# A decoder layer on eight cores: x loaded ahead of the first weights, and the first step reordered

## The chip, the cores and the metric

The kernel runs on the 8 cores of one Trainium2 chip. Each core computes two of the sixteen sequences and nothing passes between the cores. The metric is the device time in microseconds (us) of the slowest core; the profile shows one execution, on that core.

## The reference, cut

One decoder layer on x (16 x 256 x 512, float32): gated attention with L2-normed queries, keys and values and a squared-ReLU score, then cross attention against `ctx`, then a feed-forward layer with 4-bit weights. After each of the three a residual and a layer norm follow. Only the first part is touched:

```python
qg = _split_heads(tokens @ Wqg)
kv = _split_heads(tokens @ Wkv)
queries, gates = (qg[..., :DK], qg[..., DK:])
keys, values = (kv[..., :DK], kv[..., DK:])
queries, keys, values = (l2norm(queries), l2norm(keys), l2norm(values))
sim = jnp.einsum('bhid,bhjd->bhij', queries, keys)
attn = jnp.square(jax.nn.relu(1.0 - r * (1.0 - sim)))
aggr = jnp.einsum('bhij,bhjd->bhid', attn, values)
out = tanh_norm(aggr) * jnp.tanh(jax.nn.silu(gates))
x = _layernorm(x + (out * exp(ls_hws)) @ Wo)
```

## The kernel before

A core holds two sequences (b = 0, 1) of two row tiles (t = 0, 1) of 128 rows each. The 16 heads go in four groups, and (group, sequence) pairs are the eight steps of the attention. Numbers are kept as a float16 high part and a float16 low part, and every product is three matmuls (high x high, high x low, low x high).

**Weights.** A weight arrives by DMA in float32, in stages of 384 KB. Stage n is one 128-row slice `kt` of `w_qg` (n even; queries and gates) or of `w_kv` (n odd; keys and values). ScalarE (ACT) makes the high part (`split_weights`, L553), VectorE (DVE) the low part (L770). Stages 0 to 7 are the first head group, 8 to 10 belong to the second; all eleven are split ahead of step 0 by lists that are written out by hand. A slot is loaded anew when its low part is made: SyncE (SP) waits for the count `s_wlo` before loads 8 and on.

**x.** A row tile of x is transposed by four TensorE (PE) matmuls against an identity (`transpose_x`, L331) into a PSUM bank. ACT copies the high part out (`x_high`, L615) and DVE makes the low part (`x_low`, L776).

**First step.** `project_first(kt)` (L342) runs 18 matmuls for each of the four `kt`: three kinds (0: queries and keys, 1: values, 2: gates), two row tiles, three passes. Kind 2 reads only what `w_qg` brings, kinds 0 and 1 (columns of both or of `w_kv`) need the stage of `w_kv` too. Before, every `project_first(kt)` waits at its head for both stages. After the first one, PE broadcasts a small vector (L538) for which ACT waits before stage 4. Between `project_first(2)` and `(3)`, PE transposes x tile (1, 0), inside `(3)` tile (1, 1).

Step 0 on ACT: the copy of the bank and its squares (`chunk`, L564 and L572) for kinds 0 and 1, then Silu and Tanh of the gates (L579, L581). On DVE: sums of squares (`sum_squares`, L793 and L796), the scaling and splitting (`norm`; for queries and keys L810, L813, L815, for values L807), and the copy of transposed queries and keys (`copy_qkT`, L782). GpSimd (POOL) raises the sums to the power -1/2 (L717, L720) between `sum_squares` and `norm`. PE then goes on with step 1's projections (L367), the transposes of the normed rows (L386) and the scores (L398), whose result ACT takes (L587, L592).

Each engine works through its own list in order, and semaphores join the lists; no scheduler moves anything.

Of the kernel before, what the change touches and what calls it, by code (L numbers as in the profile page):

```python
# [21 lines left out]
P = 128  # L22
# [63 lines left out]
def attention_phase(nc, mem, xs, ident, ident16, x, w_qg, w_kv, w_o, ls_iaw, ls_hws, fw):  # L86
# [11 lines left out]
    TT = T // P  # L98
# [14 lines left out]
    def sem(name):  # L113
        return mem.sem("a_" + name)
# [5 lines left out]
    STAGES, FIRST = 4, 8  # L120
# [68 lines left out]
    s_wlo = sem("w_low")  # L189
# [41 lines left out]
    s_vre = sem("variance_guarded")  # L231
    s_rst = sem("row_rsqrt")
    s_x1 = sem("x1_ready")

# [58 lines left out]
    def sync(sp, asides):  # L295
        def load_x(b):
            sp.dma_start(xs[:, b], x[b].rearrange("(t p) d -> p t d", p=P)).then_inc(s_xin[b], 16)

        def load_weights(first, last):
            for n, (kind, i, kt, m) in list(enumerate(ALL_STAGES))[first:last]:  # L300

                if n >= FIRST:
                    sp.wait_ge(s_wlo, n - (FIRST if n < FIRST + STAGES else STAGES) + 1)
                if kind == "wo":
                    src, dst = w_o[i * DV:(i + 1) * DV, :], slots[slot_of(n)][:, 0:D]
                else:
                    src = (w_qg, w_kv)[m][kt * P:(kt + 1) * P, i * HG * HC:(i + 1) * HG * HC]
                    dst = slots[slot_of(n)]
                sp.dma_start(dst, src).then_inc(s_stage[slot_of(n)], 16)

        load_weights(0, 2)
        load_x(0)
        load_weights(2, 4)
        sp.dma_start(ls[:, 0:H], ls_iaw.rearrange("(a h) -> a h", a=1)).then_inc(s_ls, 16)
        sp.dma_start(ls[:, H:2 * H], ls_hws.rearrange("(a h) -> a h", a=1)).then_inc(s_ls, 16)
        load_weights(4, FIRST)
        load_x(1)
        fw.load_scales(sp)
        at = FIRST
        for s, aside in enumerate(asides):  # L320

            last = min(sum(len(part) for part in SPLITS[:s + 1]) + STAGES - 1, len(ALL_STAGES))
            load_weights(at, last)
            aside()
            at = last
        load_weights(at, len(ALL_STAGES))

    def tensor(pe):
# [4 lines left out]
            ins.then_inc(s_xtr, 1)  # L333

        def project_first(kt):
            pe.wait_ge(s_wlo, STAGE_NO["w", 0, kt, 1] + 1)
            for kind in range(3):
                for t in range(TT):
                    if kt == 0 and kind == 0:
                        pe.wait_ge(s_xT, t + 1)  # L340
                    for n, (a, c) in enumerate(PASSES):
                        ins = nc.tensor.matmul(first[kind][t][:], xT[a][:, kt, t * P:(t + 1) * P],  # L342
                                               w[0][:, c, kt, kind * 512:(kind + 1) * 512],
                                               start=(kt == 0 and n == 0), stop=(kt == KT - 1 and n == 2))
                    if kt == KT - 1:
                        ins.then_inc(s_pp, 1)
                if kt == KT - 1 and kind == 1:
                    pe.wait_ge(s_xT, TT + 1)
                    transpose_x(1, 1)
# [181 lines left out]
        pe.wait_ge(fw.s_id, 1)  # L531
        pe.wait_ge(s_xin[0], 16)
        transpose_x(0, 0)
        transpose_x(0, 1)
        project_first(0)
        pe.wait_ge(s_cst, 1)
# [11 lines left out]
    def scalar(act):  # L548
# [70 lines left out]
        def step(s, gap=no_gap):  # L619
            a, u = s - 1, s - 2  # L620
            if s == 0:
                x_high(1, 0)
                chunk(0, 0, 0)
                chunk(0, 0, 1)
                x_high(1, 1)
                chunk(0, 1, 0)
                chunk(0, 1, 1)
                gates(0, 0)
                chunk(1, 0, 0)
                chunk(1, 0, 1)  # L630
                gates(0, 1)
                fw.copy_scales(act, mem.banks[6])
                split_weights(0, [0, 1])
                return
# [54 lines left out]
            aggregate_tanh(a, 0)  # L689
            aggregate_tanh(a, 1)  # L690

        split_weights(-1, range(2), BEFORE)
        x_high(0, 0)
        x_high(0, 1)
        split_weights(-1, range(2, 4), BEFORE)
        act.wait_ge(s_lsb, 1)
        nc.scalar.activation(els[:], lsb, ACT.Exp).then_inc(s_els, 1)
        split_weights(-1, range(4, BEFORE), BEFORE)
        act.wait_ge(s_cch, 4)
        return step, tail  # L700

    def gpsimd(pool):
# [62 lines left out]
    def vector(dve):  # L765
# [112 lines left out]
        def step(s, gap=no_gap):  # L878
            a, u = s - 1, s - 2
            proj, attend, out = s < S, 0 <= a < S, u >= 0  # L880
            if s == 0:
                x_low(1, 0)
                sum_squares(0, 0)
                sum_squares(0, 1)
                x_low(1, 1)
                norm(0, 0)
                norm(0, 1)
                sum_squares(0, 2)
                sum_squares(0, 3)
                copy_qkT(0, 0)  # L890
                sum_squares(1, 0)
                norm(0, 2)
                norm(0, 3)
                sum_squares(1, 1)
                norm(1, 0)
                copy_qkT(0, 1)
                norm(1, 1)
                return
            if s == 1:
# [119 lines left out]
            gap(8)  # L1019
            layernorm(1)  # L1020

        split_weights(-1, range(2), BEFORE)
        x_low(0, 0)
        x_low(0, 1)
        split_weights(-1, range(2, 6), BEFORE)

        dve.wait_ge(s_els, 1)
        nc.vector.tensor_scalar(els1[:], els[:, 0:H], 1.0, None, ALU.add).then_inc(s_cch, 1)
# [6 lines left out]
        nc.vector.tensor_scalar(c_qk[:, :, 0, :], r_in[:].rearrange("p (g h) -> p g h", g=NG), WS, None,  # L1035
                                ALU.mult).then_inc(s_cch, 1)
        dve.wait_ge(s_cch, 4)
        split_weights(-1, range(6, BEFORE), BEFORE)

        return step, tail  # L1040

# [1291 lines left out]
```

## Time and profile before

| | |
|---|---|
| time, median of 3 runs | 457.69 us (457.57 to 457.83) |
| profiled execution | 455.97 us, of which the span of the slowest core is 454.2 us |
| spans of the 8 cores | 447.5 to 454.2 us |
| PE, DVE, ACT, POOL busy | 88%, 79%, 62%, 51% of the span |

The span runs from the first to the last instruction. The matmuls of a busy PE overlap, so its busy share is not a share of its peak. What a change at the start is worth is read from the order in which the engines wait for one another there, and from which of those waits the work behind hangs on.

### The profile page before, as it was taken

Reading aid. Unit: us, or ns where it says so; the run is one execution under the profiler, and the core shown is the slowest. Engines: PE = TensorE matmul, PEld = TensorE weight load, DVE = VectorE, ACT = ScalarE, POOL = GpSimd, SP = SyncE. Lnnn points to the kernel's source line nnn. Section 1 sums busy time; section 2 is a strip of 40 time slices with the busy share of each in tenths; the row PEclk is TensorE's granted clock in tenths of the full one; section 3 lists DMA queues with packets and bytes.
Section 4 is the critical chain, followed back from the end, with each engine's and each line's share of the span. In section 5 each row is a group of like instructions: output and inputs, shape, how many; then the busy total and the mean of one; then the engine's idle time right before and its main releaser. Section 6 shows DMA issues by size and latency. Waiting matters only on the chain.

```text
span 454.2 us, 7211 instructions; the slowest of 8 cores (447.5 to 454.2 us)
## 1 busy us (share of the span) xinstructions
PE 401.9 (88%) x2388; PEld 216.6 (48%) x2388; DVE 360.6 (79%) x740; ACT 280.3 (62%) x609; POOL 232.4 (51%) x265
## 2 busy tenths in 40 slices
PE   1999999999899799999996789868988999999782
PEld 1454654545465355554663333322444556656440
DVE  1589799888888877875899879907999687877994
ACT  2575987584686564737272258535768797657551
POOL 9335353544534344445444046423756896557762
PEclk9999999999999999999999999988999999999997
DMA  8960432543605212105001000160000000000001
GB/s 194 309 161 1 104 95 61 149 116 71 160 19 170 61 46 80 27 0 128 1 12 51 9 0 14 52 181 17 2 0 0 2 0 1 3 0 1 24 26 46
DMA packets 15665, 27.18 MB, mean 60 GB/s; under 512 B 2824, under 2 KB 7304, under 8 KB 15500
## 3 DMA queue, kind: packets, MB, share of 16 engines
q1 hardware_dynamic: 15628, 26.72, 21.7%
q8 instruction: 19, 0.31, 0.3%
q14 instruction: 18, 0.15, 0.1%
HBM read 22.50 MB, written 1.05 MB: 52 GB/s over the span
## 4 chain that ended last, share of the span: by engine, by line
PE 42%; DVE 29%; ACT 9%; issue 6%; POOL 5%; DMA 4%; SPq 4%; POOLq 0%; ACTq 0%; DVEq 0%
PE bank L367 13%; PE bank L450 6%; PE bank L342 4%; PE bank L415 3%; PE bank L1832 3%; SPq L1368 3%; DVE r_w L770 3%; PE bank L1447 2%; DVE c_mx L1630 2%; DMA r_out<-in_down_packed 2%; DMA xs<-in_x 2%; PE bank L1845 2%; PE bank L1403 2%; POOL a_rno L717 2%; DVE r_wo L770 1%
## 5 line engine op out<-in xcount | busy, mean ns | idle before, releaser
L367 PE MATMUL bank<-r_w,r_x_parts 128*128 128x512 f16 x504 | 115.9, 379 | 2.2 <-DVE r_w L770 2.2
L717 POOL TENSOR_TENSOR a_rno<-a_ssq,a_neg_half 128x8 f32<-128x8 f32 (+1 forms) x32 | 48.1, 1504 | 67.1 <-DVE a_ssq L796 66.7
L367 PEld LDWEIGHTS bank<-r_w,r_x_parts 128*128 128x128 f16 x504 | 47.4, 98 | 54.8 <-DVE r_w L770 3.2
L1600 POOL TENSOR_TENSOR r_v<-r_scores,r_v 128x512 f16<-128x512 f32 x32 | 39.3, 1232 | 54.7 <-ACT r_scores L1523 54.4
L1630 DVE TENSOR_REDUCE c_mx<-bank 128x1 f32<-128x512 f32 x64 | 42.8, 681 | 11.5 <-PE bank L1403 11.3
L1832 PE MATMUL bank<-r_ctx,r_w 128*128 128x256 f16 x352 | 45.7, 272 | 6.4 <-DVE r_wo L2016 4.9
L450 PE MATMUL bank<-r_wo,r_out_t 128*128 128x512 f16 x192 | 43.8, 379 | 1.5 <-DVE r_out_t L787 1.4
L1523 ACT ACTIVATE r_scores<-bank 128x512 f32<-128x512 f32 x64 | 37.9, 597 | 10.0 <-PE bank L1424 9.7
L1832 PEld LDWEIGHTS bank<-r_ctx,r_w 128*128 128x128 f16 x352 | 32.6, 98 | 23.4 <-issue 11.4
L770 DVE SCALAR_TENSOR_TENSOR r_w<-r_stage,r_w 128x256 f16<-128x256 f32 (+1 forms) x56 | 31.3, 614 | 8.8 <-ACT r_w L553 8.7
L724 POOL TENSOR_TENSOR a_ari<-a_ass,a_neg_half 128x4 f32<-128x4 f32 x16 | 19.4, 1215 | 29.6 <-DVE a_ass L823 29.6
L1447 PE MATMUL bank<-r_scores,c_vT 128*128 128x512 f32 x64 | 32.7, 591 | 0.0
L415 PE MATMUL bank<-r_v,r_scores 128*128 128x128 f32 x256 | 31.8, 277 | 0.4 <-ACT r_scores L592 0.4
L415 PEld LDWEIGHTS bank<-r_v,r_scores 128*128 128x128 f32 x256 | 30.3, 192 | 1.9 <-ACT r_scores L592 0.8
L732 POOL TENSOR_TENSOR r_gate<-r_gate,a_acc 128x512 f32<-128x512 f32 x16 | 17.9, 1118 | 25.9 <-DVE a_acc L836 25.9
L1522 ACT ACTIVATE r_v<-bank 128x512 f16<-128x512 f32 x32 | 19.0, 595 | 18.4 <-PE bank L1424 18.2
L553 ACT ACTIVATE r_w<-r_stage 128x256 f16<-128x256 f32 (+1 forms) x56 | 25.7, 537 | 7.4 <-DMA r_stage<-in_w_qg 3.7
L450 PEld LDWEIGHTS bank<-r_wo,r_out_t 128*128 128x128 f16 x192 | 18.5, 98 | 24.0 <-DVE r_out_t L787 2.5
L564 ACT ACTIVATE r_raw<-bank 128x512 f32<-128x512 f32 x30 | 18.3, 611 | 18.6 <-DVE r_qk L815 13.9
L793 DVE TENSOR_REDUCE a_ssq<-r_squares 128x8 f32<-128x512 f32 (+1 forms) x32 | 21.8, 680 | 6.5 <-ACT r_squares L572 6.4
L2016 DVE SCALAR_TENSOR_TENSOR r_wo<-bank,gu_scale,r_wo 128x256 f32<-128x256 f32 x44 | 19.6, 475 | 6.5 <-ACT r_wo L1887 6.0
L2016 DVE SCALAR_TENSOR_TENSOR r_stage<-bank,gu_scale,r_stage 128x256 f32<-128x256 f32 x43 | 19.4, 477 | 6.6 <-ACT r_stage L1887 6.0
(179 smaller groups left out, 865.0 us busy)
## 6 DMA issues: line engine op xcount, KB each, us to landing
r_stage<-in_w_qg SPq DMA_DIRECT2D x14, 384.0 KB, 4.2
r_stage<-in_w_kv SPq DMA_DIRECT2D x14, 384.0 KB, 4.7
r_stage<-in_w_o SPq DMA_DIRECT2D x16, 256.0 KB, 2.9
r_stacks<-r_ctx SPq DMA_DIRECT2D x48, 32.0 KB, 1.9
r_stage<-in_gate_up_packed SPq DMA_DIRECT2D x2, 704.0 KB, 8.6
r_wo<-in_down_scales SPq DMA_DIRECT2D x1, 1408.0 KB, 13.0
xs<-in_x SPq DMA_DIRECT2D x2, 512.0 KB, 11.4
r_ctx<-in_ctx SPq DMA_DIRECT2D x4, 256.0 KB, 5.9
```

What stands on the lines that cost most here:

```text
L367: ins = nc.tensor.matmul(pp[t][:], xT[a][:, kt, b * T + t * P:b * T + (t + 1) * P], w[k % 2][:, c, kt, kind * 512:(kind + 1) * 512], start ...
L415: ins = nc.tensor.matmul(value_bank(a, pair)[:, it, e, :], att[:, pair, e, jt * T + it * P:jt * T + (it + 1) * P], v_n[:, a % 2, jt, h * D ...
L450: ins = nc.tensor.matmul(y[t][:], oT[:, op, h, t * P:(t + 1) * P], wo[k % 2][:, wp, h, :], start=(begins and h == 0 and n == 0), stop=(END ...
L553: ins = nc.scalar.activation(dst[HI], src, ACT.Copy, scale=WS)
L717: nc.gpsimd.tensor_tensor(r, ssq[:, j, 0:heads], neg_half[:, 0:heads], ALU.pow).then_inc(s_pow, 1)
L770: ins = nc.vector.scalar_tensor_tensor(out=dst[LO], in0=src, scalar=WS, in1=dst[HI], op0=ALU.mult, op1=ALU.subtract)
L1447: ins = nc.tensor.matmul(bank[:], vT[:, u, lt - LTS, h, :], wgt[:, h % 2, lt, :], start=first, stop=last)
L1523: nc.scalar.activation(wgt[:, h % 2, lt, :], scoreT[j % 2][:], ACT.Exp, scale=SCALE).then_inc(s_exp, 1)
L1600: nc.gpsimd.tensor_tensor(w_lo[:, n % W_RING, :], wgt[:, h % 2, lt, :], w_hi[:, n % W_RING, :], ALU.subtract).then_inc(s_wlo, 1)
L1630: nc.vector.tensor_reduce(mx[:, u % 2, j:j + 1], score[j % 2][:], AXX, ALU.max, negate=True).then_inc(s_mx, 1)
L1832: ins = nc.tensor.matmul(bank[:, e * TB:(e + 1) * TB], fw.w_gu[:, h, g, j * P:(j + 1) * P], xT[:, c, g, b * TB:(b + 1) * TB], start=(c == ...
L2016: nc.vector.scalar_tensor_tensor(out=half, in0=z_bank(m)[:, TB:2 * TB], scalar=fw.gu_scale[:, h, n % J, g:g + 1], in1=half, op0=ALU.mult, ...
```

## The change

Four edits. x of sequence 0 is loaded first, as two loads of 256 KB (one for each row tile, each with its own semaphore), then the weight stages 0 to 3. The first `project_first` runs the gates first, and these wait for stage 0 alone; each kind now has its own wait. ACT and DVE split x tiles (0, 0) and (0, 1) ahead of stage 0, and x tile (1, 0) ahead of stages 8 to 10 instead of behind them. In step 0, DVE does `sum_squares(0, 2)` between the two `norm`s of the queries and keys, and the second `copy_qkT` ahead of `norm(1, 0)`.

```diff
-        load_weights(0, 2)
-        load_x(0)
-        load_weights(2, 4)
+        for t in range(TT):
+            sp.dma_start(xs[:, 0, t], x[0, t * P:(t + 1) * P]).then_inc((s_xin[0], s_xin_rest)[t], 16)
+        load_weights(0, 4)
...
         def project_first(kt):
-            pe.wait_ge(s_wlo, STAGE_NO["w", 0, kt, 1] + 1)
-            for kind in range(3):
+
+            for kind in ((2, 0, 1) if kt == 0 else range(3)):
+                pe.wait_ge(s_wlo, STAGE_NO["w", 0, kt, 0 if kt == 0 and kind == 2 else 1] + 1)
...
         transpose_x(0, 0)
+        pe.wait_ge(s_xin_rest, 16)
         transpose_x(0, 1)
...
-        split_weights(-1, range(2), BEFORE)
         x_high(0, 0)
         x_high(0, 1)
-        split_weights(-1, range(2, 4), BEFORE)
+        split_weights(-1, range(4), BEFORE)
         act.wait_ge(s_lsb, 1)
         nc.scalar.activation(els[:], lsb, ACT.Exp).then_inc(s_els, 1)
-        split_weights(-1, range(4, BEFORE), BEFORE)
+        split_weights(-1, range(4, FIRST), BEFORE)
         act.wait_ge(s_cch, 4)
+        x_high(1, 0)
+        split_weights(-1, range(FIRST, BEFORE), BEFORE)
...
                 norm(0, 0)
+                sum_squares(0, 2)
                 norm(0, 1)
-                sum_squares(0, 2)
                 sum_squares(0, 3)
...
                 sum_squares(1, 1)
+                copy_qkT(0, 1)
                 norm(1, 0)
-                copy_qkT(0, 1)
                 norm(1, 1)
```

DVE's lists ahead of step 0 change as ACT's do (`x_low` for `x_high`).

PE, the first projections before (banks 0 and 1 are kind 0, 2 and 3 kind 1, 4 and 5 kind 2; `r_x_parts` is the split x):

```order
L331 MATMUL bank5<-ident,xs 128x128 x4
L342 MATMUL bank0<-r_w0,r_x_parts 128x512 x3
L342 MATMUL bank1<-r_w0,r_x_parts 128x512 x3
L342 MATMUL bank2<-r_w0,r_x_parts 128x512 x3
L342 MATMUL bank3<-r_w0,r_x_parts 128x512 x3
L342 MATMUL bank4<-r_w0,r_x_parts 128x512 x3
L342 MATMUL bank5<-r_w0,r_x_parts 128x512 x3
L538 MATMUL bank6<-r_out 128x32
```

And now:

```order
L332 MATMUL bank5<-ident,xs 128x128 x4
L344 MATMUL bank4<-r_w0,r_x_parts 128x512 x3
L344 MATMUL bank5<-r_w0,r_x_parts 128x512 x3
L344 MATMUL bank0<-r_w0,r_x_parts 128x512 x3
L344 MATMUL bank1<-r_w0,r_x_parts 128x512 x3
L344 MATMUL bank2<-r_w0,r_x_parts 128x512 x3
L344 MATMUL bank3<-r_w0,r_x_parts 128x512 x3
L541 MATMUL bank6<-r_out 128x32
```

The two banks of the gates moved to the front; nothing else moved on PE.

ACT ahead of step 0, before (`r_w1` are stages 8 to 10, two pieces each; the row `r_x_parts` is x tile (1, 0); `r_raw` is the first copy of step 0):

```order
L553 ACTIVATE r_w0<-r_gate 128x512
L553 ACTIVATE r_w1<-r_stage 128x256 [waits a_stage_loaded0]
L553 ACTIVATE r_w1<-r_stage 128x512
L553 ACTIVATE r_w1<-r_stage 128x256 [waits a_stage_loaded1]
L553 ACTIVATE r_w1<-r_stage 128x512
L553 ACTIVATE r_w1<-r_stage 128x256 [waits a_stage_loaded2]
L553 ACTIVATE r_w1<-r_stage 128x512
L615 ACTIVATE r_x_parts<-bank7 128x4x128 [waits a_x_transposed,a_constant_chain]
L564 ACTIVATE r_raw<-bank0 128x512 [waits a_chunk_projected]
```

And now:

```order
L556 ACTIVATE r_w0<-r_gate 128x512
L618 ACTIVATE r_x_parts<-bank7 128x4x128 [waits a_x_transposed,a_constant_chain]
L556 ACTIVATE r_w1<-r_stage 128x256 [waits a_stage_loaded0]
L556 ACTIVATE r_w1<-r_stage 128x512
L556 ACTIVATE r_w1<-r_stage 128x256 [waits a_stage_loaded1]
L556 ACTIVATE r_w1<-r_stage 128x512
L556 ACTIVATE r_w1<-r_stage 128x256 [waits a_stage_loaded2]
L556 ACTIVATE r_w1<-r_stage 128x512
L567 ACTIVATE r_raw<-bank0 128x512 [waits a_chunk_projected]
```

The wait for PE's transposes of x tile (1, 0) now stands ahead of the three stages, which stood ahead of it.

## Rows read from the trace of the kernel before

**Rows 1.** Cores: span and mean granted clock of each core.

```profile
core 1: 452.9 us, clock 0.983
...
core 6: 454.2 us, clock 0.987
```

**Rows 2.** Chain of work that ended last, by time: start us, us, what.

```profile
1.63 8.32 DMA xs<-in_x
...
37.63 0.69 DVE r_scores L782
...
47.83 1.65 ACT r_w L553 x4
```

**Rows 3.** Busy by stretch: stretch, us, PE, PEld, DVE, ACT, POOL (instructions), clock, DMA.

```profile
12.00:44.00 32.00, 30.89 (x175) 14.90 (x176) 24.99 (x54) 20.45 (x43) 14.13 (x16) 1.00 0.53 161
44.00:120.00 76.00, 71.30 (x481) 40.44 (x478) 66.69 (x138) 54.27 (x123) 33.31 (x34) 1.00 0.37 100
```

**Rows 4.** Timeline of core 6: start us, us, engine, line, what [idle before].

```profile
6.45 0.68 SPq L297 DMA_DIRECT2D xs<-in_x  x1
...
8.00 0.94 ACT L553 ACTIVATE r_w<-r_stage 128x256 f16<-128x256 f32 x2 [2.01 <-DMA r_stage<-in_w_kv]
...
8.96 1.03 DVE L770 SCALAR_TENSOR_TENSOR r_w<-r_stage,r_w 128x256 f16<-128x256 f32 x2 [1.92 <-ACT r_w L553]
...
10.09 1.94 PE L331 MATMUL bank<-ident,xs 128*128 128x128 f32 x8 [10.09 <-DMA xs<-in_x]
...
12.68 5.58 PE L342 MATMUL bank<-r_w,r_x_parts 128*128 128x512 f16 x18 [0.65 <-DVE r_x_parts L776]
...
13.52 1.96 DVE L770 SCALAR_TENSOR_TENSOR r_w<-r_stage,r_w 128x256 f16<-128x256 f32 x4
...
18.53 6.65 PE L342 MATMUL bank<-r_w,r_x_parts 128*128 128x512 f16 x30
```

**Rows 5.** Timeline of core 1, the same start.

```profile
8.64 0.93 ACT L553 ACTIVATE r_w<-r_stage 128x256 f16<-128x256 f32 x2 [1.94 <-DMA r_stage<-in_w_kv]
10.47 1.94 PE L331 MATMUL bank<-ident,xs 128*128 128x128 f32 x8 [10.47 <-DMA xs<-in_x]
...
13.06 4.56 PE L342 MATMUL bank<-r_w,r_x_parts 128*128 128x512 f16 x18 [0.65 <-DVE r_x_parts L776]
```

**Rows 6.** Timeline of core 0: its first 18 projections.

```profile
11.24 6.16 PE L342 MATMUL bank<-r_w,r_x_parts 128*128 128x512 f16 x18 [0.65 <-DVE r_x_parts L776]
```

**Rows 7.** Page, DMA issues: what, queue, count, KB each, us to landing.

```profile
r_stage<-in_w_o SPq DMA_DIRECT2D x16, 256.0 KB, 2.9
...
xs<-in_x SPq DMA_DIRECT2D x2, 512.0 KB, 11.4
```

**Rows 8.** Timeline of core 6, from x tile (1, 0) to the first copy_qkT.

```profile
22.03 2.82 ACT L553 ACTIVATE r_w<-r_stage 128x256 f16<-128x256 f32 x6
...
26.31 0.60 PE L331 MATMUL bank<-ident,xs 128*128 128x128 f32 x4
...
27.01 0.60 ACT L615 ACTIVATE r_x_parts<-bank 128x512 f16<-128x512 f32 x1 [2.16 <-PE bank L331]
...
27.59 0.60 ACT L564 ACTIVATE r_raw<-bank 128x512 f32<-128x512 f32 x1
...
28.71 0.69 DVE L793 TENSOR_REDUCE a_ssq<-r_squares 128x8 f32<-128x512 f32 x1 [0.38 <-ACT r_squares L572]
...
31.74 0.69 DVE L810 TENSOR_TENSOR r_raw<-r_raw,a_rno 128x512 f32<-128x512 f32 x1 [0.45 <-POOL a_rno L720]
...
37.01 0.17 DVE L796 TENSOR_SCALAR a_ssq<-a_ssq 128x4 f32<-128x4 f32 x1
...
37.63 0.69 DVE L782 COPY r_scores<-bank 128x1024 f16<-128x1024 f16 x1 [0.45 <-PE bank L386]
...
43.12 0.60 ACT L564 ACTIVATE r_raw<-bank 128x512 f32<-128x512 f32 x1 [2.69 <-DVE r_qk L815]
44.55 1.26 ACT L587 ACTIVATE r_scores<-bank,a_bias 128x512 f32<-128x512 f32 x2 [0.35 <-PE bank L398]
```

More of the change, by code:

```diff
@@ L233, in attention_phase @@
     s_x1 = sem("x1_ready")
+    s_xin_rest = sem("x_rest_loaded")
     PROJECTING = 10
@@ L335, in project_first @@
         def project_first(kt):
-            pe.wait_ge(s_wlo, STAGE_NO["w", 0, kt, 1] + 1)
-            for kind in range(3):
+            for kind in ((2, 0, 1) if kt == 0 else range(3)):
+                pe.wait_ge(s_wlo, STAGE_NO["w", 0, kt, 0 if kt == 0 and kind == 2 else 1] + 1)
                 for t in range(TT):
-                    if kt == 0 and kind == 0:
+                    if kt == 0 and kind == 2:
                         pe.wait_ge(s_xT, t + 1)
@@ L621, in step @@
             if s == 0:
-                x_high(1, 0)
                 chunk(0, 0, 0)
@@ L881, in step @@
             if s == 0:
-                x_low(1, 0)
                 sum_squares(0, 0)
@@ L1020, in tail @@
             layernorm(1)
-        split_weights(-1, range(2), BEFORE)
         x_low(0, 0)
         x_low(0, 1)
-        split_weights(-1, range(2, 6), BEFORE)
+        split_weights(-1, range(6), BEFORE)
         dve.wait_ge(s_els, 1)
@@ L1037, in vector @@
         dve.wait_ge(s_cch, 4)
-        split_weights(-1, range(6, BEFORE), BEFORE)
+        split_weights(-1, range(6, FIRST), BEFORE)
+        x_low(1, 0)
+        split_weights(-1, range(FIRST, BEFORE), BEFORE)
         return step, tail
```

## The prediction

> **What bounds the kernel now.** I read the views from coarse to fine. First the cores: the slowest, core 6, has 454.2 us, and core 1, one of three just under it, 452.9 [rows 1]. So what happens to both kinds of core counts. Then the chain of waits. It begins with the load of x, 8.32 us from 1.63 on, runs over PE, and at 37.63 it passes to DVE (`copy_qkT`), later to ACT's weight splits [rows 2]. The busy table by stretch says how close this handover is: from 12 to 44 us PE is busy 30.89 of 32 us, from 44 to 120 us 71.30 of 76, and DVE 66.69 of 76 [rows 3]. Two engines run nearly level, so moving one of them earlier is worth only what the other allows.
>
> Then the timeline of the start. PE's first transpose waits for x until 10.09; the first projection begins at 12.68, behind the split of x [rows 4]. From there PE has no long wait, so its whole lead can be carried back to this point. The last view is the timeline around x tile (1, 0): ACT is idle for 2.16 us ahead of `x_high(1, 0)`, with stages 8 to 10 already behind it, and DVE waits for PE only 0.45 us before `copy_qkT` [rows 8]. In the kernel before, that idle time is where stages 8 to 10 are hidden.
>
> **Part 1, the loads and the gates first.** In core 6 the stage of `w_kv` (768 KB loaded by then) was taken by ACT at 8.00 and x (1280 KB) by PE at 10.09, so they landed at about 7.95 and 10.0. With x in front, stage 0 is complete after 512 + 384 = 896 KB, a quarter of the way between: about 8.45. From there ACT's high part is 0.94 us, DVE's low part 1.03, with 0.2 for semaphores: the gates can start at 10.64 instead of 12.68, 2.04 us earlier [rows 4]. Bounds: the 896 KB lie between the two landings, so the start lies between 10.1 and 12.2. The split of x leaves the path: x lands in front of everything. Stage 1 (1280 KB, as late as x before, 10.0) is split by 12.2, and the six matmuls of the gates cover the time from 10.64 to about 13. Splitting the load of x adds one issue on SP, which is free since the loads queue behind one another anyway.
>
> In core 1 the same two landings were 8.58 and 10.41 [rows 5], which gives 9.04 for stage 0 and a start at 11.23 instead of 13.06: 1.83 earlier.
>
> **Part 2, the pace of the first matmuls.** Once PE is warm, 30 projections take 6.65 us, 0.222 each, so 18 would take 4.0 [rows 4]. The first 18 took 5.58 in core 6, 4.56 in core 1 and 6.16 in core 0 [rows 4 to 6]: the first of them run at the lower of the two clocks (1.2 against 2.4 GHz), for a time that differs by core, and cost 0.6 to 2.2 us more. The table of stretches prints a granted clock of 1.00 there, so only the durations show it. When the clock rises after the change no row can tell; I take 5.5 us for the 18 on every core, the middle, with 4.56 and 6.16 as ends. Core 6 then gains 2.04 + 0.08 = 2.1 us up to the transposes of x tile (1, 0); core 1, which had been lucky with its clock, ends its 18 at 16.73 against 17.62 and gains only 0.9. Nothing stops PE on the way: stages 2 and 3 were split by 15.48 [rows 4], 0.7 before they are wanted at about 16.2, and the second load of x, issued at 6.45, took 2 x 11.4 - 8.3 = 14.5 us [rows 4, 7] and is there at 21, while PE now comes for it at 26.31 - 2.1 = 24.2 [rows 8]. The other direction is bounded by the same row: PE cannot be more than about 3 us earlier, since stage 3 would not be split.
>
> Here the Trainium skill has a figure that is larger than the rows. Its page "TensorE: Matmul & The Clock Gate" (Part 1) says that one and the same kernel showed 6, 11 or 14 cold matmuls from run to run. At the difference of the two paces that would be an estimated 1.3 to 2.9 us instead of 0.6 to 2.2, and with its middle PE's gain, by that page, would be 0.7 us smaller and my time 0.7 higher; the rows decide, and I stay with 5.5.
>
> **Part 3, x tile (1, 0) ahead of stages 8 to 10.** This is the part that costs. Count from T, the start of PE's transposes of x tile (1, 0), at 26.31 before [rows 8]. Before, `x_high(1, 0)` began at T + 0.70, the first copy of step 0 at T + 1.28, `sum_squares(0, 0)` at T + 2.40 and `norm(0, 0)`, behind POOL, at T + 5.43. From `norm(0, 0)` to the end of `sum_squares(0, 3)` (37.18) DVE worked 5.44 us without a break, and then waited 0.45 us for PE; `copy_qkT(0, 0)` began at T + 11.32.
>
> Now three stages stand between `x_high(1, 0)` and the first copy. On ACT they take 2.5 to 2.8 us (2.82 in the row with its gaps); on DVE three times 0.98 (1.96 for two stages in rows 4), 2.9. ACT's first stage is ready at T + 1.28 + 0.94 = T + 2.2, so DVE's three end at T + 5.1, and `sum_squares(0, 0)`, whose squares come at about T + 4.9, begins there: 2.7 us later than before, counted from T. The way over POOL stays 3.03 us: `norm(0, 0)` at T + 8.1. Then the same 5.44 us of DVE: `copy_qkT(0, 0)` at T + 13.55, with PE's transposes long ready. Against T + 11.32 that is 2.2 us more; the 0.45 us of waiting on PE is used up in it. Further on, `norm(1, 0)` moves behind the second `copy_qkT` (0.69), and ACT's next copy, which had waited 2.69 us for it at 43.12, falls that much further back; a wait of 0.35 for the scores at 44.55 goes in return [rows 8]. ACT thus loses 2.5, DVE 2.2. I take 2.4 us. The new wait on ACT has these queued behind it: stages 8 to 10, the whole of step 0, and through the slots' count also SP's loads 12 to 14, which have over 15 us of room, as their splits come at 47.83 and later [rows 2].
>
> The earlier `sum_squares(0, 2)` only exchanges two neighbours on DVE; ACT's squares that wait for it come sooner, but PE then waits for `norm(0, 1)`. I cost it at nothing; its ends are 0.8 us either way, one such reduction with its neighbour.
>
> **The sum.** Core 6: -2.1 + 2.4 = +0.3, span 454.5. Core 1: -0.9 + 2.4 = +1.5, span 454.4. Two more cores stand near core 1, each with its own moment at which the clock rises (0.8 us either way), and the slowest of several near-equal ones lies above their middle; I add 0.3. The span goes from 454.2 to 454.8, the profiled execution from 455.97 to 456.6, and with the median 1.72 above that execution, the forecast is 457.7 + 0.6 = **458.3 us**. About 0.2% (0.9 us) is what a measurement of this kernel can tell from no change, so by sign this is "the same", near its upper edge. As ends of this case alone: 457.2 to 459.4.
>
> **Rival 1, PE's lead carries through (faster).** If step 1 and what follows hang on PE and not on DVE and ACT, the 2.1 us arrive in full: 457.7 - 2.1 + 0.3 = 455.9. For it: PE is the fuller engine (94% from 44 to 120 us [rows 3]), and stages 8 to 10 are not needed before step 2, so they might slip into gaps. Against it: the chain leaves PE at 37.63, DVE has only 0.45 us to spare there, and both lists are in order, so the three stages can't be passed. It decides if T falls to 23.5 or less, or the DVE time between T and `copy_qkT` grows by less than 1 us. Chance 27%.
>
> **Rival 2, the first weights come no earlier (slower).** Stage 0 is now third in the queue. If the loads of x cost the queue more than their bytes, stage 0 lands where x landed, at 10.0, the gates begin at 12.2, and PE gains 0.5 instead of 2.0 while the 2.4 us of part 3 stay: +1.9, 459.6 us. A late rise of the clock (6.16 instead of 5.5) does the same with 0.7 us. It decides from a gain at T of under 1.2 us. For it: the first loads come at no even pace: the 512 KB of x took 2 us after the 768 KB ahead of it, which were there only at 7.95. Against it: sixteen loads of 256 KB took 2.9 us each from issue to landing [rows 7], so small loads as such are not slow here. Chance 26%.
>
> The skill's page "DMA: Bandwidth & Descriptors" (Rules for kernel authors) speaks against the split: it asks for at least 1 MiB in a DMA and for small transfers to be joined into one, and gives a fixed cost of about 2 us a DMA, fitted on another issuing path. If that fixed cost came on top once, an estimate by that page is a start of the gates at 12.6, which is this rival; by the row of 2.9 us it does not.
>
> **How the numbers follow.** Forecast 47%, rival 1 27%, rival 2 26%. Faster by over 0.2% (under 456.8): nearly all of rival 1, 27%. Slower by over 0.2% (over 458.6): a good third of the forecast's case and most of rival 2, 39%. Within: 34%. The range takes in rival 1's middle and rival 2's middle with half its spread: 455.9 to 460.0.
>
> **What would show it.** In the profile after: PE's first gates at 10 to 11 and not behind x; PE's transposes of tile (1, 0) at about 24 (core 6's kind) with ACT idle before them for over 4 us; the first copy of step 0 at T + 3.8; the first `copy_qkT` at T + 13.5 with no wait for PE; `norm(1, 0)` ending later than 43.0; PE waiting longer than before in step 1. The prediction is wrong if `copy_qkT(0, 0)` comes at T + 12.5 or less, or if DVE's lateness at 44 us does not show again at 60 us.

## The result and the profile after

The changed kernel takes 459.18 us (median of 21 runs, before 457.57 beside it); the ratio is **1.0052 [1.0029, 1.0075]**. The ratio compares the means of the fast runs, 19 on each side, as a few runs on either side fell in a slower state of the chip. By it the change costs about 2.4 us, by the two medians 1.6, where +0.6 was forecast. The profiled execution took 463.87 us, 462.1 of them the span of core 7; it is the longest of the 19. The median core of a run stands at 452.98 us on average; in the runs of before beside the experiments it stands at 450.5. So it is not one unlucky core that got slower, but all of them, by about as much as the mean time.

The cores after (core 7 the slowest; core 6 was it before):

```profile
core 0: 460.0 us, clock 0.973
core 1: 452.2 us, clock 0.985
...
core 6: 453.2 us, clock 0.980
core 7: 462.1 us, clock 0.969
```

The timeline of core 6 after, PE only, to lay beside [rows 4, 8] of the same core:

```profile
4.26 1.94 PE L332 MATMUL bank<-ident,xs 128*128 128x128 f32 x8 [4.26 <-DMA xs<-in_x]
9.99 6.47 PE L344 MATMUL bank<-r_w,r_x_parts 128*128 128x512 f16 x18 [3.79 <-DVE r_w L773]
...
24.51 0.60 PE L332 MATMUL bank<-ident,xs 128*128 128x128 f32 x4
...
41.83 0.83 PE L400 MATMUL bank<-r_scores 64*128 64x256 f16 x12
44.80 4.45 PE L369 MATMUL bank<-r_w,r_x_parts 128*128 128x512 f16 x12 [2.13 <-ACT r_squares L575]
```

x is there at 4.26 instead of 10.09. The gates begin at 9.99 and wait for their weights, no longer for x. T, the transposes of x tile (1, 0), comes at 24.51 instead of 26.31. Up to here PE is ahead by 1.8 us. Later comes one wait of 2.13 us for ACT, and the 12 matmuls behind it take 4.45 us; the same 12 take 2.75 elsewhere in this timeline.

ACT in the same core:

```profile
25.21 0.60 ACT L618 ACTIVATE r_x_parts<-bank 128x512 f16<-128x512 f32 x1 [4.88 <-PE bank L332]
25.71 2.58 ACT L556 ACTIVATE r_w<-r_stage 128x256 f16<-128x256 f32 x6
28.19 0.58 ACT L567 ACTIVATE r_raw<-bank 128x512 f32<-128x512 f32 x1
...
43.66 0.60 ACT L567 ACTIVATE r_raw<-bank 128x512 f32<-128x512 f32 x1 [3.29 <-DVE r_qk L818]
```

And DVE:

```profile
26.67 2.90 DVE L773 SCALAR_TENSOR_TENSOR r_w<-r_stage,r_w 128x256 f16<-128x256 f32 x6
29.48 0.68 DVE L796 TENSOR_REDUCE a_ssq<-r_squares 128x8 f32<-128x512 f32 x1
...
32.51 0.69 DVE L813 TENSOR_TENSOR r_raw<-r_raw,a_rno 128x512 f32<-128x512 f32 x1 [0.75 <-POOL a_rno L723]
...
37.68 0.68 DVE L785 COPY r_scores<-bank 128x1024 f16<-128x1024 f16 x1
...
41.10 0.68 DVE L785 COPY r_scores<-bank 128x1024 f16<-128x1024 f16 x1
41.70 0.68 DVE L813 TENSOR_TENSOR r_raw<-r_raw,a_rno 128x512 f32<-128x512 f32 x1
...
42.87 0.69 DVE L818 TENSOR_TENSOR r_qk<-r_raw,r_qk 128x512 f16<-128x512 f32 x1
```

ACT is idle for 4.88 us ahead of x tile (1, 0) (2.16 before, [rows 8]); the three stages follow it in 2.58 us on ACT and 2.90 on DVE, and step 0 on both engines is late by most of that, counted from T. The first `copy_qkT` (37.68) no longer waits for PE. `norm(1, 0)` runs from 41.70 to 43.56, behind the second `copy_qkT` at 41.10; ACT's copy that needs it starts at 43.66 after 3.29 us of waiting, and PE waits for what ACT does next.

Busy by stretch in core 6 after; the clock is the last column but two, and [rows 3] has 1.00 in both long stretches:

```profile
12.00:44.00 32.00, 30.46 (x176) 14.51 (x174) 23.37 (x52) 18.37 (x40) 14.65 (x16) 1.00 0.51 161
44.00:47.00 3.00, 2.20 (x8) 0.89 (x9) 2.90 (x7) 3.00 (x7) 0.58 (x1) 0.77 0.01 3
47.00:50.00 3.00, 3.00 (x19) 1.14 (x18) 1.12 (x3) 2.56 (x6) 1.74 (x3) 0.66 0.46 133
44.00:120.00 76.00, 71.03 (x464) 39.95 (x465) 65.39 (x136) 55.10 (x124) 31.62 (x33) 0.98 0.35 100
```

The granted clock fell to one half (1.2 of 2.4 GHz) for 3.4 us, from 45.6 on in this core. All eight cores of this run show such a piece, beginning between 43.6 and 47.5 us; no core of before has one between 20 and 100 us.

**The measure for the rest.** The time of the slowest core also carries what happens far behind the change, so the runs are compared at four places, medians over the eight cores of the profiled execution: the start of the first projection, the time of the first 18 (up to the start of the matmul behind them), T, the way from T to the 400th matmul (about 77 us), and the 1300th matmul (about 219 us). The extra matmuls of some runs are not counted in. "Median core" is the span of a run's median core, averaged over the runs. Some expectations count the time at a place 0.24 us higher than this table, from another zero.

| kernel | first | 18 take | T | T to 400th | 1300th | median core | ratio to before |
|---|---|---|---|---|---|---|---|
| before | 12.47 | 5.60 | 25.88 | 50.45 | 218.5 | 450.5 | |
| after | 10.07 | 6.42 | 24.74 | 53.67 | 220.6 | 453.0 | 1.0052 [1.0029, 1.0075] |
| e1 | 9.61 | 6.19 | 23.71 | 50.50 | 216.4 | 448.5 | 0.9992 [0.9959, 1.0026] |
| e2 | 9.96 | 6.29 | 24.35 | 50.46 | 217.0 | 449.5 | 0.9982 [0.9943, 1.0021] |
| e3 | 11.75 | 5.25 | 25.22 | 52.80 | 220.2 | 453.0 | 1.0055 [1.0016, 1.0094] |
| e4 | 9.79 | 6.16 | 23.92 | 52.33 | 218.4 | 451.9 | 1.0034 [0.9989, 1.0079] |
| e5 | 9.63 | 6.26 | 23.97 | 50.50 | 216.6 | 448.7 | 1.0015 [0.9982, 1.0049] |
| e6 | 9.98 | 4.46 | 22.55 | 51.45 | 216.2 | 448.3 | 1.0010 [0.9971, 1.0049] |
| e7 | 11.31 | 6.00 | 25.78 | 50.48 | 218.4 | 450.6 | one run |
| e8 | 9.80 | 5.76 | 23.58 | 52.79 | 218.5 | 452.9 | 1.0026 [0.9993, 1.0059] |
| e9 | 9.67 | 5.77 | 23.84 | 50.49 | 216.5 | 448.1 | one run |
| e10 | 11.90 | 5.76 | 25.40 | 50.45 | 218.0 | 451.3 | 1.0034 [1.0002, 1.0066] |
| e11 | 10.05 | 5.85 | 23.98 | 50.48 | 216.6 | 449.2 | 0.9980 [0.9938, 1.0023] |
| e12 | 9.75 | 6.16 | 24.22 | 53.68 | 220.0 | 452.7 | 1.0026 [0.9992, 1.0060] |

Read down the column from T to the 400th matmul: the values fall into groups (50.5; 51.5; 52.3; 52.8; 53.7), and which part of the change is in a kernel decides the group. After arrives at T 1.14 us earlier than before and needs 3.22 more from there; the difference, 2.1 us, is still there at the 1300th matmul, and the median core is 2.5 later.

The columns are not equally firm. Up to T three of the kernels have the same instructions (before, e3, e10), and their T runs from 25.2 to 25.9. Eight others have the changed start unaltered (after, e1, e2, e4, e5, e8, e11, e12), and theirs runs from 23.6 to 24.7. So a difference of under 1 us at T between two single profiles shows nothing; over the groups the change gains 1.4 us there, and the pair above has the latest T of either group. The way from T to the 400th matmul repeats within 0.1 us in each group.

### The profile page after: what moved, and what is told of

The parts are those of the page before. It is cut to its first block, busy times and chain, and to the rows that moved or that the text cites. A ratio compares the mean times of both kernels' runs of the same rounds, so it can differ in the third digit from the quotient of the medians.

```text
span 462.1 us, 7212 instructions; the slowest of 8 cores (449.5 to 462.1 us)
## 1 busy us (share of the span) xinstructions
PE 411.1 (89%) x2388; PEld 218.7 (47%) x2388; DVE 360.5 (78%) x740; ACT 280.5 (61%) x609; POOL 232.6 (50%) x265
## 4 chain that ended last, share of the span: by engine, by line
PE 43%; DVE 30%; ACT 8%; issue 6%; POOL 5%; DMA 4%; SPq 4%; POOLq 0%; ACTq 0%; DVEq 0%
PE bank L369 13%; PE bank L452 7%; PE bank L417 4%; DVE r_w L773 4%; PE bank L1835 3%; PE bank L344 3%; SPq L1371 3%; DMA r_out<-in_down_packed 2%; PE bank L1450 2%; DVE c_mx L1633 2%; POOL a_rno L720 2%; PE bank L1406 2%; PE bank L1848 2%; DVE a_ssq L796 2%; DMA r_stage<-in_w_qg 2%
## 5 line engine op out<-in xcount | busy, mean ns | idle before, releaser
L369 PE MATMUL bank<-r_w,r_x_parts 128*128 128x512 f16 x504 | 117.3, 382 | 3.8 <-ACT r_squares L575 2.1
L452 PE MATMUL bank<-r_wo,r_out_t 128*128 128x512 f16 x192 | 46.3, 394 | 1.5 <-DVE r_out_t L790 1.4
```

The costliest lines, as they stand in the source:

```text
L369: ins = nc.tensor.matmul(pp[t][:], xT[a][:, kt, b * T + t * P:b * T + (t + 1) * P], w[k % 2][:, c, kt, kind * 512:(kind + 1) * 512], start ...
L452: ins = nc.tensor.matmul(y[t][:], oT[:, op, h, t * P:(t + 1) * P], wo[k % 2][:, wp, h, :], start=(begins and h == 0 and n == 0), stop=(END ...
```

## The experiments

**e1, the three late stages put back.** The changed kernel, with stages 8 to 10 again ahead of x tile (1, 0):

```diff
 # ACT
-        split_weights(-1, range(4, FIRST), BEFORE)
+        split_weights(-1, range(4, BEFORE), BEFORE)
         act.wait_ge(s_cch, 4)
         x_high(1, 0)
-        split_weights(-1, range(FIRST, BEFORE), BEFORE)
 # DVE
-        split_weights(-1, range(6, FIRST), BEFORE)
+        split_weights(-1, range(6, BEFORE), BEFORE)
         x_low(1, 0)
-        split_weights(-1, range(FIRST, BEFORE), BEFORE)
```

> The changed kernel with x tile (1, 0) again behind stages 8 to 10 on ACT and DVE; all else as changed. My theory (the three stages behind the wait for x tile (1, 0) make ACT and DVE late, PE then waits 2.1 us in one piece at about 44 us, and its clock falls): PE's transposes of tile (1, 0) stay at about 24.7, the first copy_qkT comes at 11.3 us after them instead of 13.2, no wait of 2 us and no fall of the clock near 46 us; step 2's first projections about 3 us earlier than in the changed kernel (near 54 instead of 57) and 1 us earlier than before; the time about 1 us under that of before, ratio 0.998. Rival (the late loads of stages 8 to 10 are what delays x tile (1, 0)): its split comes only behind them, PE stalls at tile (1, 1), and the time is that of the changed kernel or worse, ratio 1.004 or more.

From T to the 400th matmul 50.50 us, as before (50.45): the move of the three stages is the whole loss, and PE's lead of 2.2 us at T reaches the 1300th matmul undiminished. In PE's timeline (core 2) the wait behind the scores is short and the 12 matmuls run at full pace:

```profile
41.72 2.77 PE L369 MATMUL bank<-r_w,r_x_parts 128*128 128x512 f16 x12 [0.78 <-ACT r_squares L575]
```

The median core gains 2.0 us. The time shows no gain: 0.9992, with an interval that covers the expected 0.998 and 1. That gap is taken up under e10.

**e2, loads and gates alone.** The kernel before with x ahead, the gates first, and the splits of x (0, 0) and (0, 1) ahead of stage 0; step 0 as before.

```diff
-        load_weights(0, 2)
-        load_x(0)
-        load_weights(2, 4)
+        for t in range(TT):
+            sp.dma_start(xs[:, 0, t], x[0, t * P:(t + 1) * P]).then_inc((s_xin[0], s_xin_rest)[t], 16)
+        load_weights(0, 4)
...
+            for kind in ((2, 0, 1) if kt == 0 else range(3)):
```

> The same as the run with the splits put back, and step 0 on DVE again in the order of before (both norms, then both sums of squares; norm(1, 0) ahead of the second copy_qkT), so that only the loads, the gates first and the split order of stages 0 to 3 are left of the change. My theory: the step-0 order is worth little, within 0.5 us of the run with the splits put back; it should be a little better there, as norm(1, 0) frees ACT's copy 0.7 us sooner: ratio 0.997. Rival (the step-0 order is what lets PE keep its lead): 1 us or more slower than the run with the splits put back.

50.46 us from T on, as in e1. The new order of step 0 is thus worth nothing where the stages stand in their old place. The expected ratio of 0.997 lies in the interval, and so does 1.

**e3, the late stages alone.** The kernel before with x tile (1, 0) ahead of stages 8 to 10 on both engines, nothing else.

```diff
 # ACT (and the same on DVE with x_low and range(6, ...))
-        split_weights(-1, range(4, BEFORE), BEFORE)
+        split_weights(-1, range(4, FIRST), BEFORE)
+        x_high(1, 0)
+        split_weights(-1, range(FIRST, BEFORE), BEFORE)
...
-                x_high(1, 0)
```

> The kernel before with one part of the change: x tile (1, 0) ahead of stages 8 to 10. My theory: PE's transposes of tile (1, 0) stay at about 25.9; copy_qkT comes at 13.2 us after them instead of 11.3; PE waits 2 us or more in one piece at about 45 us, the clock falls there, and step 2 begins 3 to 4 us later than before; time +3 us, ratio 1.007. Rival (PE's lead is what exposes the wait, so without it the three stages cost little): +1 us or less.

It costs 2.35 us from T on (52.80 against 50.45) and is slower by 0.55%, where 0.7% was expected. That confirms the place of the loss. But no core's clock falls between 20 and 100 us, against what I held likely after seeing the changed kernel. In PE's timeline (core 5) the lateness comes as two waits:

```profile
38.33 2.76 PE L367 MATMUL bank<-r_w,r_x_parts 128*128 128x512 f16 x12 [1.85 <-ACT r_squares L572]
...
44.91 0.83 PE L398 MATMUL bank<-r_scores 64*128 64x256 f16 x12 [0.78 <-DVE r_scores L783]
45.67 2.76 PE L367 MATMUL bank<-r_w,r_x_parts 128*128 128x512 f16 x12
```

The granted clock of the stretch that holds the second one (same core):

```profile
44.00:47.00 3.00, 2.22 (x20) 1.13 (x20) 2.93 (x6) 2.30 (x5) 0.30 (x1) 1.00 0.01 3
```

**e4, the wait filled.** The changed kernel with eight extra matmuls in PE's long wait; nothing reads their result.

```diff
+            pe.wait_ge(fw.s_scl, 1)
+            for _ in range(8):
+                nc.tensor.matmul(mem.banks[6][:], ident16[:], w[0][:, HI, 0, 0:512], start=True, stop=True)
```

> The changed kernel with 8 extra matmuls of 512 columns on PE (into bank 6, never read) in the wait behind the first scores; they take 1.7 us of the 2.13 us. My theory (the fall of the clock is part of the cost): no fall near 46 us, the 12 matmuls behind the wait take 2.75 us instead of 4.08, the wait still ends at the same squares, and from step 2 on all is about 0.8 us earlier than in the changed kernel; ratio to before 1.002 to 1.003. Rival (only ACT's and DVE's lateness counts, PE has slack behind it): the clock stays up and step 2 onward is not earlier, ratio as the changed kernel's, 1.004 to 1.005.

PE's timeline (core 0):

```profile
42.43 1.90 PE L470 MATMUL bank<-r_w,ident 128*128 128x512 f16 x8
44.63 2.76 PE L369 MATMUL bank<-r_w,r_x_parts 128*128 128x512 f16 x12 [0.30 <-ACT r_squares L578]
```

Counted from T, the 12 matmuls begin no earlier (T + 20.3 in both kernels, on every core), but take 2.76 instead of 4.45; the clock stays at 1.00 on all cores, and T to the 400th matmul falls from 53.67 to 52.33. So of the 3.2 us that the change loses behind T, **1.3 are the fall of the clock and 1.9 the lateness of ACT and DVE**. In the time this can't be seen (1.0034, its interval covers 1 and after's value).

**e5**, the kernel of e1 again beside another set of runs of before:

> The run with the splits put back (x tile (1, 0) behind stages 8 to 10, all else as changed) once more, for its end. In its first profile it stood 2.1 us ahead of the kernel before from step 2 to 218 us (median of the cores), but its time was only 0.1% (0.3% either way) under it. My theory (the lead stays, and what differs behind 218 us is when each core's clock falls there, by chance): the lead at 218 us is 1.5 to 2.5 us again, the ratio to before 0.995 to 0.997. Rival (the lead is used up behind 240 us, where PE waits for loads and other engines): the ratio stays at 0.999 or above, and the stretch from 218 us to the end is longer than before's in most cores.

Every place repeats within 0.3 us, and so does the gain of the median core. The expected ratio of 0.995 to 0.997 missed: it is 1.0015 [0.9982, 1.0049], and again the time is not told from that of before.

**e6, PE kept busy ahead of the gates.** e1 with 30 small matmuls between the transposes of x and the first projections; the bank is overwritten by the first projection.

```diff
+        pe.wait_ge(fw.s_id16, 1)
+        for _ in range(30):
+            nc.tensor.matmul(mem.banks[0][:, 0:P], ident16[:], ident16[:], start=True, stop=True)
```

> The run with the splits put back, and 30 matmuls of the identity by itself (128 columns, into bank 0, which the projections clear later) on PE between the transposes of x tile (0, 1) and the first projections, where PE waits 4 us for stage 0; they take about 3.2 us at the lower clock. My theory (PE's clock rises later in the changed kernel because it idles between the transposes and the gates, so that the first 18 take 6.2 to 6.4 us instead of 5.3 to 5.6): the 18 take 4.0 to 5.2 us, and everything from there on is 1.2 to 2 us earlier than with the splits put back alone; ratio to before 0.992 to 0.994. Rival (the later rise is chance, or only full matmuls count): the 18 take 6.2 us again.

PE's timeline (core 2):

```profile
9.53 4.34 PE L344 MATMUL bank<-r_w,r_x_parts 128*128 128x512 f16 x18 [0.31 <-DVE r_w L775]
...
14.48 7.94 PE L344 MATMUL bank<-r_w,r_x_parts 128*128 128x512 f16 x36 [0.28 <-DVE r_w L775]
...
26.22 0.66 PE L332 MATMUL bank<-ident,xs 128*128 128x128 f32 x4 [0.77 <-DVE r_x_parts L781]
```

The first 18 take 4.46 us instead of 6.26, so the slow pace of the first matmuls hangs on what PE does ahead of them and not on the matmuls. T is 1.4 us earlier than in e5, yet only 0.5 of it reaches the 1300th matmul: the row at 26.22 shows PE waiting for DVE's split of x tile (1, 0), which stands behind the three stages; it waits so on five of the eight cores. The expected ratio of 0.992 to 0.994 missed: it is 1.0010 [0.9971, 1.0049].

**e7, the gates not first.** e1 with x ahead, but the kinds in the old order and one wait for both stages:

```diff
-            for kind in ((2, 0, 1) if kt == 0 else range(3)):
-                pe.wait_ge(s_wlo, STAGE_NO["w", 0, kt, 0 if kt == 0 and kind == 2 else 1] + 1)
+            pe.wait_ge(s_wlo, STAGE_NO["w", 0, kt, 1] + 1)
+            for kind in range(3):
```

> The run with the splits put back, but the first projections again in the order queries and keys, values, gates, waiting for both stages; x still loaded ahead. My theory: the first projection begins when stage 1 is split, at about 11.6 to 12.2 instead of 10; with the clock rising at about the same moment the 18 then take less, 5.3 to 5.6, so that of 1.7 us only about 1 is lost at tile (1, 0): PE there at 24.9 instead of 23.95. Rival (the order of the kinds gives the whole gain): PE there at 25.7 or later.

T is at 25.78, within the 25.2 to 25.9 of the old start and over 1 us behind every profile of the changed one, where 24.9 was expected. The rival expectation held: x loaded first gives nothing that can be seen without the gates first and their wait for one stage only. Whether the gates first would gain with x loaded in its old place, no run shows. PE waits 5.14 us for stage 1's low part and then runs its first 18 matmuls in 6.70 (core 5):

```profile
11.38 6.70 PE L344 MATMUL bank<-r_w,r_x_parts 128*128 128x512 f16 x18 [5.14 <-DVE r_w L772]
```

**e8, the late stages with step 0 as before.** The changed kernel, with DVE's step 0 in its old order:

```diff
-                sum_squares(0, 2)
                 norm(0, 1)
+                sum_squares(0, 2)
...
-                copy_qkT(0, 1)
                 norm(1, 0)
+                copy_qkT(0, 1)
```

> The changed kernel with the step-0 order of before on DVE (x tile (1, 0) still ahead of stages 8 to 10). My theory (one wait of 2.1 us on PE, made by the second copy_qkT ahead of norm(1, 0), lets the clock fall; in two shorter waits it does not): PE waits about 1.5 us ahead of the second chunk of projections and 0.8 us ahead of the scores, the clock does not fall at 46 us, and step 2 begins about 1 us earlier than in the changed kernel, counted from tile (1, 0) about 2.3 us later than before; ratio 1.002 to 1.004. Rival (the lateness of ACT and DVE alone lets it fall, in whatever order): a fall near 46 us on all cores and no gain over the changed kernel.

52.79 us from T on, as in e3 and 0.9 less than after. PE's timeline (core 4) shows the two waits of e3, and no core's clock falls:

```profile
36.63 2.76 PE L369 MATMUL bank<-r_w,r_x_parts 128*128 128x512 f16 x12 [1.85 <-ACT r_squares L575]
...
43.21 0.83 PE L400 MATMUL bank<-r_scores 64*128 64x256 f16 x12 [0.78 <-DVE r_scores L785]
```

So the change's own order of step 0 moves PE's two waits (1.85 and 0.78 us) together into one of 2.13. The waiting becomes 0.5 us shorter, and by e4 the clock takes 1.3 for it.

**e9, one load of x.** e1 with x of sequence 0 as one load of 512 KB.

```diff
-        for t in range(TT):
-            sp.dma_start(xs[:, 0, t], x[0, t * P:(t + 1) * P]).then_inc((s_xin[0], s_xin_rest)[t], 16)
+        load_x(0)
```

> The changed kernel with the three late stages put back behind step 0's first pieces (as in e1 and e5), and with x of the first sequence loaded ahead of the weights as one transfer of 512 KB instead of two of 256 KB. My theory: the halves as such carry no cost and nearly no gain; PE's transposes of the second x tile and the first projection stand within 0.3 us of e5's (median of the cores 9.87), and T, the transposes of x tile (1, 0), within 0.4 us of e5's 24.21. Rival, by the Trainium skill (DMA: Bandwidth & Descriptors, Rules for kernel authors, joined transfers and a fixed cost of about 2 us for each): one load in place of two lets the weights land about 2 us earlier, so the first projection begins near 8 and T is 1.5 to 2 us earlier. Other side: with one load, the first x tile is there later and ACT's and DVE's split of x begins later, so the first projection moves to 10.5 or more. One look, no rounds.

First projection 9.67 (e5 9.63), T 23.84 (23.97): of the 2 us of the rival nothing shows. A difference of under 1 us between the two ways to load x would be hidden in the scatter of T.

**e10 to e12, the late waits filled.** In e1 and e5 the median core ends 2 us earlier and the slowest hardly does. Behind the 1300th matmul, over the 88 cores of the profiled runs up to e9, the way to the end is about 228 us + 0.4 for each us at half clock + 1.0 for each us of one wait of PE at about 305 us (a least-squares fit, standard error 0.3 us). In before, falls of the clock follow PE's waits at about 240 and 295 us. Three kernels (before, e1, after) got 22 extra matmuls in these waits, whose results are overwritten:

```diff
             aggregate(a, 1)
+            fill(4)
             gap(0)
             transpose_o(u, 0, True, None)
+            fill(3)
             gap(1)
             transpose_o(u, 1, True, None)
+            fill(3)
...
+            if (u, j) == (1, PAIR):
+                after(pe, s_exp, SLOTS * u + j - 1)
+                for _ in range(12):
+                    nc.tensor.matmul(scoreT[j % 2][:], stk_c[0:KS, u, 0, 0:P], stk_x[u][0:KS, 0, :], start=True, stop=True)
```

> The kernel before, with 22 extra matmuls whose results are overwritten: 4, 3 and 3 in PE's three waits around the output transposes at about 238 to 242 us (1.16, 0.79 and 0.79 us), and 12 in its wait for the maxima row at about 293 to 296 us (3.1 to 3.4 us). Nothing else is touched. Theory: the stretch behind 218 us differs between cores by the time at half clock and by one wait for the load of the down weights; over the cores seen so far it is 227.8 us + 0.405 for each us at half clock + 0.98 for each us of that wait. With the waits filled, the granted clock no longer falls at 241 to 246 and 294 to 304 us on any core; the half-clock time there, 0 to 10 us per core, goes, so the median core ends 2 to 3.5 us earlier (450.5 to about 447.5) and the time falls by 2 to 5 us (ratio 0.989 to 0.996). Rival: the falls move to the next wait, or the earlier PE only waits longer for the load of the down weights at 305 to 309 us; then the median core gains under 1 us and the time stays within 0.3%.

> The changed kernel with the three late stages put back (as in e1 and e5) and the same 22 extra matmuls in the waits at 238 to 242 and 293 to 296 us. Theory: PE's lead of about 2 us at 218 us reaches the median core anyway (448.6 against 450.5 in e1 and e5) and is lost only in the slowest core, by falls of the clock and by the wait for the down weights; with the falls gone the slowest core keeps more of it: 1 to 2 us less than e10, ratio to before 0.985 to 0.993. Rival: the slowest core is set by the wait for the down weights, which does not move with PE; then the time equals e10's within 0.5 us although the median core is 1.5 to 2 us earlier.

> The changed kernel as it is, with the same 22 extra matmuls in the waits at 238 to 242 and 293 to 296 us; the fall of the clock at 44 to 48 us is left as it is. Theory: the loss of 2.1 us at 218 us is untouched, so against e10 the median core is 2 to 2.5 us later and the time 2 us longer (ratio to before about 0.994 to 1.0). Rival: the loss of the change is made or amplified by the late falls (its cores had 7 to 20 us at half clock behind 218 us, those of before 0 to 10); then e12 comes within 1 us of e10.

The falls at 241 to 246 us are gone on all 24 cores, as is the one behind the filled wait at about 295. The forecast of a shorter time missed in all three. e10 is slower than before, barely clear of no change (1.0034 [1.0002, 1.0066], 0.989 to 0.996 expected), and its median core gains nothing. e11 is at 0.9980 (0.985 to 0.993 expected) and e12 at 1.0026 (0.994 to 1.0 expected). The timeline of e10, core 6:

```profile
296.80 1.36 SPq L1127 DMA_DIRECT2D r_out<-in_down_packed  x2
...
309.44 0.62 DVE L1183 TENSOR_SCALAR r_w<-r_out,to_low 128x512 uint16<-128x512 uint16 x2 [8.43 <-DMA r_out<-in_down_packed]
...
310.71 0.61 PE L1411 MATMUL bank<-r_stacks,r_gate 96*128 96x512 f16 x1 [6.76 <-DVE c_mx L1642]
```

and its busy table there:

```profile
293.00:305.00 12.00, 10.07 (x42) 4.30 (x40) 3.04 (x6) 4.59 (x8) 2.31 (x2) 1.00 0.50 120
305.00:313.00 8.00, 2.29 (x5) 0.54 (x5) 3.56 (x7) 1.09 (x2) 0.00 (x0) 0.67 0.37 120
```

PE arrives earlier at 305 us and waits there longer: DVE, which owes it a maximum, stands in its list behind the decoding of the down weights, whose load SP issues only at 296.80. In e10 this load is used between 301.2 and 309.4 us on the eight cores. New falls of the clock appear, at 307 us on five cores of e10 and at 266 us on three, and at 303 to 308 us on five cores each of e11 and e12.

So the rival expectation of e10 came nearer: the waits and falls move on. In the profiles of e10 and e11 the slowest core is the one whose load of the down weights comes last, and there an earlier start doesn't bring it forward: in e11 it is issued at 294.75 on the slowest core, 2 us earlier than in e10, and used at 308.77. Among the three kernels, e11 ends 2.2 us ahead of e10 in the median core and 2.5 in the mean of the slowest; e12 is 1.3 behind e10 in the median core and level in the slowest, where 2 were expected; in the time its rival expectation (within 1 us of e10) held. What makes the load late on one core and not on the next stays open. No version here is shown to be faster than before: e11 stands at 0.9980 [0.9938, 1.0023].

## Why the prediction was right or wrong

**Part 1, the gates.** Right in kind, a little timid: stage 0 is taken by ACT at 7.93 instead of the estimated 8.45, and the gates start at 9.99 in core 6 (10.64 forecast, just under the bounds of 10.1 to 12.2) and at 10.87 in core 1 (11.23). The bounds took the landings of one execution as fixed, and these scatter: the old start alone has its first projection at 11.75 to 12.47 in three profiles. e7 shows that x in front gives no gain at T without the gates first.

**Part 2, the pace of the first matmuls.** Mis-sized: 5.5 us for the first 18, measured 6.42 in the median of the table; the rows have 6.47 in core 6 and 6.26 in core 1. The middle of three old rows [rows 4 to 6] was no good guide, because in all three PE's transposes of x ended 0.65 us ahead of the first projection, while after the change PE stands idle there for 3.7 to 5.5 us. e6 has PE at work in that gap and gets 4.46. Over the eight kernels with the changed start the 18 take 5.76 to 6.42, over the three with the old one 5.25 to 5.76, so the direction is firm and the 6.42 of this profile is the upper end. In it 7 to 14 of the 18, by core, start about 0.43 us apart instead of 0.22; in before 3 to 10 do. The Trainium skill's page "TensorE: Matmul & The Clock Gate" (Part 1) has 6, 11 or 14 from run to run; the trace agrees, and the 0.7 us that the prediction worked out from it was nearer than the rows. The errors of parts 1 and 2 nearly cancel in core 6: T at 24.51, forecast 24.2, a gain of 1.8 instead of 2.1; in core 1 0.5 instead of 0.9.

**Part 3, the lateness.** Each milestone of the chain held, counted from T in core 6: first copy T + 3.7 (3.8 forecast), `sum_squares(0, 0)` T + 5.0 (5.1), `norm(0, 0)` T + 8.0 (8.1), `copy_qkT` T + 13.2 (13.55) without a wait for PE; ACT's copy behind `norm(1, 0)` 2.3 later (2.5). The lateness is 1.9 us at `copy_qkT`, where 2.2 was forecast for DVE and 2.4 was taken for the sum. It shows again near 60 us, as the prediction says it must: DVE's reduction at 60.60 before comes at 62.06, 1.5 us later although T is 1.8 earlier. The new order of step 0, the earlier `sum_squares(0, 2)` in it, costs nothing where the stages stand in their old place (e1 and e2 agree within 0.1 us from T on). With the stages in front it costs 0.9 us (after against e8); which of its two exchanges does that, no run separates, so pricing the first at nothing is not shown right.

**The step that failed** is the sentence that PE would wait "longer than before in step 1" without a price of its own. Part 3 priced only ACT and DVE and let PE resume at full pace. The wait came in one piece of 2.13 us, the clock fell on every core, and 1.3 us were added that no term held (e4). By cores: core 6 was forecast +0.3 and has +1.5 at the 1300th matmul, core 1 +1.5 and has +2.8; each lacks the same 1.2 to 1.3. With part 3 at 3.2 instead of 2.4 and the smaller gain at T, the forecast would have been about 1.2 us higher. That makes 1.8 of the +2.4 of the means; the rest is the gap between the median core and the slowest, larger by about 0.6 than before, of which the +0.3 for spread held half. The measured 459.18 thus lies within the stated 455.9 to 460.0 because that range was wide, not because the sum was complete.

**Rival 1** (PE's lead carries through) fell for the change as it is, and by the reason given against it: the lists are in order and can't pass the stages. Its mechanism is real once the stages stand in front again (e1, e2, e5), where 1.5 to 2.1 us reach the 1300th matmul. What it did not foresee is that the slowest core doesn't return them. **Rival 2**: its first half, weights that come no earlier, didn't happen (9.99, not 12.2). Its second, the late rise of the clock, did, and in the median of this profile the gain at T is under its sign of 1.2 us (1.14; core 6 1.8, core 1 0.5; 1.4 over the groups of kernels). Its time, 459.6, is nearer to the measured one than the forecast's 458.3, but its loads are not the reason. The Trainium skill's page "DMA: Bandwidth & Descriptors" (Rules for kernel authors) asks for at least 1 MiB in a DMA and for small transfers to be joined. e9 against e5 shows no difference between one load of 512 KB and two of 256 KB, and the gates start at 9.99, not at the 12.6 that the prediction estimates by that page; a load of 1 MiB no run has.

## What to carry to other kernels

When engines with in-order lists run level, work that stood in an idle gap isn't free to move: moving x ahead of three stages put most of their length on the path. Price a wait that an edit gives PE twice, as the wait and as the slower matmuls that may follow it, and look at whether waits are split or joined by the new order; e8 and after differ in the order of step 0 alone. And measure an early gain at a place just behind it and at the end, since a later wait (here for a load that, in one profile, came no earlier though it was issued 2 us earlier) can keep it from the slowest core.

## What the runs showed that was not expected

One wait of 2.13 us in the middle of dense work was followed by 3.4 us at half clock on all eight cores of after, and on all eight of e12; waits of 1.85 and 0.78 us, some 6 us apart, by none on the eight cores each of e3 and e8. The length of a wait alone doesn't decide it, though: at waits of 3.1 to 3.5 us near 295 us, the clock fell on six cores of before and stayed at 1.00 on two. And with PE idle for 3.7 to 5.5 us ahead of its first projections the first 18 took 6.42 us, against 5.60 before and 4.46 with small matmuls in the gap, so an engine that begins earlier but after a pause gives part of the lead back.
